# Scaling the rotated keys on ScalarE and GpSimd instead of VectorE, with the turns one tile later

**Trace summary.** The page is one execution under the profiler, slowest core; times in us unless marked ns, Lnnn a source line. Parts: engine busy times, 40 slices in busy tenths (PEclk is TensorE's granted clock), DMA queues, the critical chain, the costliest instruction groups (busy, mean ns, idle before and its releaser), DMA issues. The chain is left out here.

```text
span 2774.3 us, 49690 instructions
## 1 busy us (share of the span) xinstructions
PE 2377.3 (86%) x19160; PEld 1316.2 (47%) x19160; DVE 1715.5 (62%) x2425; ACT 1390.4 (50%) x3120; POOL 1486.1 (54%) x870
## 2 busy tenths in 40 slices
PE   3666477886986899999999999999999957887697
PEld 2454235753773344444444444444444423674486
DVE  6544796579555555565555566556566449558755
ACT  3544156755872344444444444444444435775495
POOL 3000162046011688888888888888888966015402
PEclk9667798998996899999999999999999989999899
DMA  2100001100200000000000000000000000210011
GB/s 75 41 3 3 26 1 39 38 14 2 58 19 22 1 1 1 0 1 1 1 1 1 1 1 1 1 1 1 1 1 1 1 26 1 51 26 13 20 44 30
DMA packets 37697, 39.16 MB, mean 14 GB/s; under 512 B 14725, under 2 KB 26137, under 8 KB 37465
## 3 DMA queue, kind: packets, MB, share of 16 engines
q1 hardware_dynamic: 37464, 35.98, 5.2%
HBM read 15.52 MB, written 1.05 MB: 6 GB/s over the span
## 5 line engine op out<-in xcount | busy, mean ns | idle before, releaser
L1514 POOL TENSOR_TENSOR bh_acc<-bh_acc,bh_pt 128x1024 f32<-128x1024 f32 x448 | 1057.1, 2360 | 164.8 <-ACT bh_pt L1732 115.6
L1652 DVE TENSOR_REDUCE bh_mx<-bh_psM 128x2 f32<-128x1024 f32 x512 | 625.8, 1222 | 466.8 <-PE bh_psM L1544 466.8
L1732 ACT ACTIVATE bh_pt<-bh_psS 128x1024 f32<-128x1024 f32 x512 | 524.3, 1024 | 596.0 <-PE bh_psS L1562 577.6
L1559 PE MATMUL bh_psS<-bh_qT,bh_kT 64*128 64x512 f32 x2048 | 525.4, 591 | 0.0
L1574 PE MATMUL bh_psO<-bh_pt,bh_v 128*64 128x512 f32 x2048 | 495.7, 605 | 0.0
L1562 PE MATMUL bh_psS<-bh_row,bh_sel 64*128 64x512 f32 x1024 | 408.0, 792 | 0.0
L1544 PE MATMUL bh_psM<-bh_kr,bh_qr 64*128 64x512 f32 x1024 | 236.4, 457 | 15.4 <-DVE bh_mx L1652 13.8
L1574 PEld LDWEIGHTS bh_psO<-bh_pt,bh_v 128*64 128x64 f32 x2048 | 124.3, 136 | 241.5 <-issue 152.7
L1559 PEld LDWEIGHTS bh_psS<-bh_qT,bh_kT 64*128 64x128 f32 x2048 | 193.8, 186 | 88.7 <-issue 62.4
L1544 PEld LDWEIGHTS bh_psM<-bh_kr,bh_qr 64*128 64x128 f32 x1024 | 99.8, 189 | 244.6 <-issue 240.2
L1665 DVE RECIPROCAL bh_psW<-bh_psW 128x128 f32<-128x128 f32 x128 | 121.6, 955 | 87.0 <-PE bh_psW L1585 87.0
(11 more groups left out here) (467 smaller groups left out, 4526.5 us busy)
## 6 DMA issues: line engine op xcount, KB each, us to landing
f_wqkv<-in_wqkv SPq DMA_DIRECT2D x6, 768.0 KB, 4.1
f00b_vs<-f_V SPq DMA_DIRECT2D x32, 128.0 KB, 2.3
f01b_vs<-f_V SPq DMA_DIRECT2D x32, 128.0 KB, 2.4
f10b_vs<-f_V SPq DMA_DIRECT2D x32, 128.0 KB, 2.4
f11b_vs<-f_V SPq DMA_DIRECT2D x32, 128.0 KB, 2.4
g_tab<-in_tables SPq DMA_DIRECT2D x1, 2048.0 KB, 9.0
f_w<-in_w SPq DMA_DIRECT2D x4, 341.0 KB
a_v<-a_v SPq DMA_DIRECT2D x8, 144.0 KB, 2.8
```

The costliest lines, as they stand in the source:

```text
L1514: pool.tensor_tensor(acc[:, j % 2], acc[:, j % 2], pt[:, n % RING], ALU.add).then_inc(k.summed, 1)
L1559: pe.matmul(psS[:, 2 * (n % 2) + h, :], kT[half[h], group(j) % 2, kt * P:(kt + 1) * P], qT[half[h], j % 3, :], start=True, stop=False)
L1652: dve.tensor_reduce(mx[:, j % 2, q, :, c], psM[:], axis=AX.X, op=ALU.max).then_inc(k.topped, 1)
L1732: act.activation(pt[:, n % RING], psS[:, 2 * (n % 2):2 * (n % 2) + 2, :], ACT.Exp).then_inc(k.exped, 1)
```

**Old kernel.**

| what | value |
|---|---|
| time, median of 3 runs | 2779.46 us (2778.8 to 2780.72) |
| time of the profiled execution | 2776.37 us, its span 2774.3 us |
| first to last rotated tile, each of the four phases (start to start, L998) | 86.0 or 86.1 us |
| second phase: first rotation starts, last one starts | 599.1 us, 685.16 us |
| second phase: last store of turned keys (L971) | starts 691.39 us, 0.59 us long |
| second phase, 605 to 680 us: VectorE busy | 14.89 to 14.93 us of each 15 us |
| the same stretch: granted TensorE clock in five parts of 15 us | 0.93, 0.95, 0.89, 0.89, 1.00 |
| ScalarE's three `take_y` copies, mean (L866, L867, L872) | 265, 262, 186 ns |
| starts of these three in the tile at 642.97 us | 642.97, 643.26, 643.42 us |
| ScalarE copy of 128x512 from PSUM (L969, L971) | 586, 592 ns; one starts 0.48 us after the other |
| GpSimd power (L916), table (L909), clip (L914), mean | 2925, 834, 254 ns |
| VectorE sum, rotation (four operations), scaling, mean | 1208; 1209, 676, 676, 1225; 1115 ns |

**Computes.**

```python
h = shift_token(x)
q, k, v = jnp.split(h @ wqkv, 3, axis=-1)      # 8 heads of 64 columns each
q = l2norm(q) * qs
k = l2norm(k) * ksc
q, k = rotary_xpos(q, k)
o = local_attention(q, k, v)                   # windows of 64 tokens
```

**Patch.** VectorE no longer scales the keys. ScalarE scales heads 0 to 3, one instruction for each head, with the inverse norm as a scale column and a zero bias column; GpSimd scales heads 4 to 7 with one instruction. TensorE turns queries and keys with lag 5 instead of 4, and `keep` has lag 5. ScalarE's list was `take_y`, `take_qkv`, `keep`; it is now `take_qkv`, `scale_low`, `take_y`, `keep`.

```diff
@@ gpsimd
-            pipeline(pool, NT, [(norms, 3), (tables, 1)], tail=NT)
+            def scale_high(t, s):
+                wait(pool, k.rn_done, t + 1, base)
+                wait(pool, k.rot_done, t + 1, base)
+                wait(pool, k.turned, t - 1, base)
+                pool.tensor_tensor(kn[:, s, CUT:].rearrange("p (h d) -> p h d", d=F_HD),
+                                   rot[:, s, F_INNER + CUT:].rearrange("p (h d) -> p h d", d=F_HD),
+                                   bc(g.rn[:, t, F_HEADS + LOW:], 2, F_HD), ALU.mult).then_inc(k.k_high, 1)
+
+            pipeline(pool, NT, [(norms, 3), (scale_high, 3), (tables, 1)], tail=NT)
@@ tensor
-                pe.wait_ge(k.k_scaled, t + 1 + base)
+                pe.wait_ge(k.k_low, t + 1 + base)
+                pe.wait_ge(k.k_high, t + 1 + base)
-            pipeline(pe, NT, [(turn_y, 1), (project, 2), (turn_qk, 4)], tail=NT)
+            pipeline(pe, NT, [(turn_y, 1), (project, 2), (turn_qk, 5)], tail=NT)
@@ scalar
-            pipeline(act, NT, [(take_y, 1), (take_qkv, 2), (keep, 4)], tail=NT)
+            def scale_low(t, s):
+                act.wait_ge(k.rn_done, t + 1 + base)
+                act.wait_ge(k.rot_done, t + 1 + base)
+                wait(act, k.turned, t - 1, base)
+                for h in range(LOW):
+                    cut = slice(h * F_HD, (h + 1) * F_HD)
+                    last = act.activation(kn[:, s, cut], rot[:, s, F_INNER + h * F_HD:F_INNER + (h + 1) * F_HD],
+                                          ACT.Identity, bias=g.zcol[:, 0:1],
+                                          scale=g.rn[:, t, F_HEADS + h:F_HEADS + h + 1])
+                last.then_inc(k.k_low, 1)
+
+            pipeline(act, NT, [(take_qkv, 2), (scale_low, 4), (take_y, 1), (keep, 5)], tail=NT)
@@ vector
-            def scale_k(t, s):
-                dve.wait_ge(k.rn_done, t + 1 + base)
-                dve.wait_ge(k.rot_done, t + 1 + base)
-                wait(dve, k.turned, t - 1, base)
-                dve.tensor_tensor(kn[:, s, :].rearrange("p (h d) -> p h d", h=F_HEADS),
-                                  rot[:, s, F_INNER:].rearrange("p (h d) -> p h d", h=F_HEADS),
-                                  bc(g.rn[:, t, F_HEADS:], 2, F_HD), ALU.mult).then_inc(k.k_scaled, 1)
-
-            pipeline(dve, NT, [(sums, 2), (rotate, 2), (scale_k, 3)], tail=NT)
+            pipeline(dve, NT, [(sums, 2), (rotate, 2)], tail=NT)
```

More of the change, by code:

```diff
@@ L832, in __init__ @@
         self.rn_done = sem("rn_done")
-        self.k_scaled = sem("k_scaled")
+        self.k_low = sem("k_low")
+        self.k_high = sem("k_high")
         self.turned = sem("turned")
@@ L895, in f_qkv_phase @@
         H2 = F_HD // 2
+        LOW = F_HEADS // 2
+        CUT = LOW * F_HD
         @block.sync
```

**Effect.** Change in run time: +1.2%.

The changed kernel took 2813.73 us (median of 4 runs, 2812.82 to 2814.79) against 2780.03 us (4 runs) before. The ratio is 1.0125, with a 95% interval of 1.0111 to 1.0139: 33.7 us slower. The profiled execution has a span of 2813.0 us against 2774.3 us.

A forecast was written before the change was run, and what follows sets the result against it. A ScalarE-TensorE loop of 5.4 us a tile was to bind: 5.5 us gained, less 4 for low clock, plus up to 1.5 and about 1.5, put at 4 us per phase, 16 in four: 2764 us, between 2744 and 2788.

The forecast's parts named there:

- the price of the low clock: In the loop through TensorE: two or three low-clock tiles per phase, 1.7 us each, cost 4 us per phase.
- the loop at full clock: Turn and projection 2.13 us, squares 0.92, value copy 0.49, four scalings 1.2, `take_y` with hand-over 0.69: 5.4 us a tile.
- the first tiles: At each phase's start, tiles with no scaling to wait for gain up to 1.5 us more per phase.
- what binds: Neither VectorE (4.7 us a tile) nor GpSimd (about 4.9) sets the pace; ScalarE's new order closes a loop with TensorE.
- the end of the phase: The last turns no longer queue behind two scalings, which gains about 1.5 us per phase.
- The way to the other side: Scalings take 0.40 us each in a row, low-clock tiles cost 1.7 us: loop 5.8 us, about 2790 us; slower 0.14.
- The four terms of the forecast: Per phase: 5.5 us gained in 13 loop tiles, less 4 for low clock, plus up to 1.5 and about 1.5.
- Rivals: Raised in the experiments: the later turn holds VectorE's rotation back (two `rot` slots), or ScalarE's order alone costs the time.

**Why the prediction was wrong.**

The main cause of the loss: on ScalarE the step that stores the next tile's tokens was put behind four head scalings, so TensorE and ScalarE work in turn, in a loop of 5.76 us a tile at full clock. That is hardly less than VectorE's 5.84 us before, so the change gains almost nothing there. In such a loop TensorE's low clock is paid in full, about 1.6 us for a tile whose projection falls into a low stretch (7.39 us instead of 5.76), and there was more of it: 84 us where the loop runs, in the four phases together, against 44 us in the same tiles before. This is what turned a small gain into a loss. With that step put first again and all else left changed, the kernel took 2717.0 us; as changed it took 2813.7 us, and before 2780.0 us. With filler work for TensorE in the changed kernel the loop stayed at 5.76 us, low clock fell to 10 us where the loop runs, and the time was 2775.85 us. Two steps of the prediction failed most: the price of the low clock, put at 4 us a phase where it was about 9 to 11, and the loop at full clock, put at 5.4 us where it was 5.76. A third term, a gain in the first tiles, was a loss.

- **Right: what binds.** I said that neither VectorE (4.7 us a tile) nor GpSimd (4.9) would set the pace, but a closed loop of projection, squares, value copy, scalings and token store. The profile after shows these steps in this order, each starting when the last is done. With the loop opened VectorE set the pace, at 4.71 us.
- **Wrong in size: the loop at full clock.** I said 5.4 us (its terms add to 5.43); it was 5.76. Four scalings took 1.34 us instead of 1.2: one takes 0.43 us alone, and in a row some 0.33, not 0.30. The value copy took 0.60 to the first scaling instead of 0.49, and `take_y` with its hand-over 0.80 instead of 0.69. Over 13 tiles and four phases these 0.33 us are 17 us, more than the whole gain that I forecast. The Trainium skill, "ScalarE: Activation LUTs", in the section "What ACT_TABLE_LOAD costs", gives 186 ns + 0.833 ns a column, about 93 ns more for each pointer operand, and an overlap of about 93 ns. By that rule a scaling is an estimated 425 ns, and 332 ns in a row. The trace agrees: 423 to 444 ns each, 1.34 us for four in a row.
- **Wrong: the price of the low clock.** I said 4 us per phase, two or three low-clock tiles at 1.7 us, by counting them in the kernel before. That count did not carry over. In the second phase the squares of the third tile started at 614.99 us and those of the last at 698.50: 83.5 us for 13 tiles, where 13 x 5.76 us would be 74.9. So low clock cost some 8.6 us in this phase, and by the same reckoning 8.7 to 11.1 us in the others; one such tile, from 644.72 us, took 7.39 us. The clock of the middle of the phase fell from 0.93 to 0.89, with TensorE waiting 2 us in each tile. This was not chance: eight extra turns of the identity a tile, in TensorE's idle time, gave 39.3 us back in the four phases (445.4 to 406.1), with the low clock down from 127 to 36 us. The Trainium skill, "TensorE: Matmul & The Clock Gate", in the section "What's actually happening", says that low clock is the default and that activity releases it. The trace agrees in direction: more matmuls in the same loop took the clock of its middle to 1.00.
- **Wrong: the first tiles.** I gave them up to 1.5 us of gain per phase. They lost: the squares of the third tile started 13.8 to 14.6 us after the first turn of the tokens, against 12.0 to 12.5 us before, so 1.6 to 2.6 us later in each phase. The loop is closed there too, by the squares and the value copy, before any scaling comes into it: with the order put back these squares started 11.8 to 12.3 us after the first turn.
- **Smaller than said: the end of the phase.** I expected 1.5 us. The time from the start of the last addition of the rotation to the last store's start fell from 6.2 us to 5.0 us in two phases and to 5.8 us in the other two.
- **The way to the other side was named but held too unlikely.** I took a 5.8 us loop with the full price of low clock as the bad case, at 2790 us, with a chance of 0.14 for a loss. The loop was that long, but I had kept two or three low-clock tiles a phase, and so that case too lay 24 us below the measured time. (The four terms of the forecast add to 4.5 us a phase, not 4; the difference is 2 us of 2780.)
- **Rivals.** The later turn makes VectorE wait 24.8 us in the second phase, before the last addition of its rotation. With the turn put back the kernel still took 2808.4 us, and the wait moved to the squares. The kernel before with the new order of ScalarE's list alone, without the scalings, took 2776.96 us, ratio 0.9999.

Together: with most of the low clock taken away by filler work, the four phases took 406.1 us against 409.7 before, a gain of 4 us where I had forecast 16. Without the filler they took 39 us more, and the gain was a loss of 36 us.

**What to carry to other kernels.**

Before work moves from a full engine to an idle one, follow the order of stages on the receiving engine. If what the next tile's first step waits for now stands behind the new work, two engines that overlapped will take turns; moving that one stage to the front of the list was worth 97 us here. A loop through TensorE should be priced with the clock that it will get, not with that of the kernel before: while another engine bound here, low clock cost next to nothing; on the chain it was paid in full, and there was more of it in the loop in which TensorE waited longer. An engine's idle time in the new trace (VectorE's wait for the turn) is a suspect only until a run takes it away.

**What the runs showed of the hardware that I had not expected.**

- A loop 12% shorter (5.08 us instead of 5.76, two scalings instead of four) had less than half of the low-clock time, 55 us against 127 in four phases. The kernel gained 79 us where the loop alone explains 37.
- GpSimd and VectorE slowed each other in some products of SBUF operands. VectorE's scaling of the kernel before, as its line's view gives it (least, median and largest ns), took 684 ns alone and 1212 ns as a rule:

```profile
L1004 DVE TENSOR_TENSOR f01q_kn<-f01q_rot,f_rn x16: 684/1212/1222, 605.0 to 686.9; 128x512 f32<-128x512 f32 x16
```

  The reason shows in the timeline. GpSimd's table product ran from 645.71 to 646.57 us, one scaling began at 645.89, and it ended at 647.11, 0.54 us after the table. The table product took 834 ns in the mean before and 730 ns after. The Trainium skill, "SBUF — State Buffer", in the section "SBUF: two separate sides", has an exclusive lock between a VectorE operation with two SBUF inputs and a GpSimd operation that reads SBUF; these rows agree. But VectorE's addition of the rotated parts, which also has two SBUF inputs, ran beside GpSimd's power in the kernel with the token store put first again (608.67 to 609.90 us beside 606.91 to 609.84) and took its usual 1225 ns, so the rule doesn't hold for every such pair here.
